# State-space convolution as shifted products on TensorE, and a token mixer without loops

**Trace summary.** The page is one execution under the profiler, slowest core; times in us unless marked ns, Lnnn a source line. Parts: engine busy times, 40 slices in busy tenths (PEclk is TensorE's granted clock), DMA queues, the critical chain, the costliest instruction groups (busy, mean ns, idle before and its releaser), DMA issues.

```text
span 986.3 us, 15836 instructions
## 1 busy us (share of the span) xinstructions
PE 909.3 (92%) x5667; PEld 736.5 (75%) x5667; DVE 704.6 (71%) x1422; ACT 583.0 (59%) x1004; POOL 191.5 (19%) x192
## 2 busy tenths in 40 slices
PE   5998999989988978978999999999999999978798
PEld 4998778869976545546668887778779999943467
DVE  3897699858977786763455677776558998867661
ACT  5886788657745443323127888888478777535330
POOL 3001122000013475632100121220000000027700
PEclk9999999999999997878999999999999999979999
DMA  9930343100000000010003111120000000040001
GB/s 193 213 63 1 102 161 107 44 1 1 2 1 1 1 1 1 1 27 18 1 1 113 64 65 64 65 86 34 1 2 1 2 1 2 1 168 0 1 1 44
DMA packets 29706, 40.74 MB, mean 41 GB/s; under 512 B 4704, under 2 KB 25840, under 8 KB 27312
## 3 DMA queue, kind: packets, MB, share of 16 engines
q1 hardware_dynamic: 21312, 31.38, 9.8%
q0 software_dynamic: 8320, 8.39, 5.2%
HBM read 46.97 MB, written 1.18 MB: 49 GB/s over the span
## 4 chain that ended last, share of the span: by engine, by line
PE 71%; DVE 13%; issue 6%; POOL 4%; ACT 3%; DMA 2%; DVEq 0%; POOLq 0%; SPq 0%; ACTq 0%
PE ps L719 25%; PE ps L452 22%; PE ps L1431 4%; PE ps L321 3%; DMA adjT<-in_adjT 2%; PE ps L1677 1%; DVE h_parts L847 1%; POOL big L1749 1%; PE ps L426 1%; DVE stats L275 1%; PE ps L1073 1%; PE ps L329 1%; DVE big L1281 1%; PE ps L749 1%; PE ps L745 1%
## 5 line engine op out<-in xcount | busy, mean ns | idle before, releaser
L452 PE MATMUL ps<-G,big 128*128 128x129 f32 x2048 | 234.6, 275 | 2.7 <-DVE big L578 2.6
L452 PEld LDWEIGHTS ps<-G,big 128*128 128x128 f32 x2048 | 231.1, 192 | 4.2 <-DVE big L578 3.5
L578 DVE SCALAR_TENSOR_TENSOR big<-big,F,adjT 128x512 f32<-128x512 f32 x256 | 184.3, 747 | 29.6 <-PE ps L452 7.8
L514 ACT ACTIVATE big<-ps,KF 128x512 f32<-128x512 f32 x256 | 157.9, 703 | 17.8 <-DVE big L578 14.4
L719 PE MATMUL ps<-h_parts,w_parts 128*128 128x512 f32 x576 | 163.4, 393 | 2.8 <-DVE h_parts L847 2.7
L719 PE MATMUL ps<-hT_parts,w_parts 128*128 128x512 f32 x576 | 164.1, 396 | 0.0
L847 DVE TENSOR_TENSOR h_parts<-big,h_parts 128x1024 fp32r<-128x1024 f32 x96 | 124.4, 1296 | 49.9 <-ACT h_parts L789 49.7
L784 ACT ACTIVATE big<-ps,b_T 128x512 f32<-128x512 f32 x192 | 131.4, 687 | 38.7 <-PE ps L719 38.6
L719 PEld LDWEIGHTS ps<-h_parts,w_parts 128*128 128x128 f32 x576 | 106.6, 188 | 30.0 <-DVE h_parts L847 5.9
L719 PEld LDWEIGHTS ps<-hT_parts,w_parts 128*128 128x128 f32 x576 | 109.8, 191 | 23.4
L789 ACT CAST h_parts<-big 128x1024 fp32r<-128x1024 f32 x96 | 100.8, 1050 | 4.6 <-ACT big L784 0.3
(11 more groups left out here) (303 smaller groups left out, 1196.8 us busy)
## 6 DMA issues: line engine op xcount, KB each, us to landing
big<-comb_L SPq DMA_DIRECT2D x16, 1024.0 KB, 4.8
adjT<-in_adjT POOLq DMA_DIRECT2D x8, 1024.0 KB, 31.0
expert_in<-in_L_ffn_W SPq DMA_DIRECT2D x16, 256.0 KB, 5.0
adjT<-in_L_hyinT SPq DMA_DIRECT2D x1, 2336.0 KB, 10.0
expert_in<-in_L_ffn_W SPq DMA_DIRECT2D x16, 128.0 KB, 4.5
x<-in_x SPq DMA_DIRECT2D x4, 256.0 KB, 4.7
adjT<-in_L_hyoutT SPq DMA_DIRECT2D x1, 1024.0 KB, 5.8
out<-x SPq DMA_DIRECT2D x4, 256.0 KB, 2.3
```

What stands on the lines that cost most here:

```text
L452: mm = pe.matmul(ps[:, b0 + i // 2, i % 2 * VC:(i % 2 + 1) * VC], PR[:, j % SLOTS, i * P:(i + 1) * P], G[:, sign, j, :], start=(j == 0 and ...
L514: act.activation(scaled[:, j % AHEAD, :], ps[:, 6 + k % 2, :], ACT.Identity, bias=0.0, scale=KF[:, sign, j:j + 1]).then_inc(S("scaled"), 1)
L578: dve.scalar_tensor_tensor(PR[:, j % SLOTS, :], scaled[:, j % AHEAD, :], F[:, sign, j:j + 1], adjT[:, j, c * 512:(c + 1) * 512], ALU.min i ...
```

**Timings so far.**

- time, median of 3: 987.42 us (984.93 to 990.68)
- profiled execution: 988.26 us, span 986.3 us
- busy over the span: TensorE 909.3 us, VectorE 704.6, ScalarE 583.0, GpSimd 191.5
- 287 to 318 us (state-space block, up to its first chunk): TensorE 25.39 us of 31, VectorE 23.44, ScalarE 19.41, GpSimd 10.71
- 879 to 930 us (tiles of the token mixer): TensorE 42.44 us of 51, VectorE 35.30, ScalarE 21.79, GpSimd 37.44

**Reference program.**

```python
# state-space block
zxbcdt = x @ W_in
z, xBC, dt = jnp.split(zxbcdt, [D_INNER, D_INNER + CONV_DIM], axis=-1)
xp = jnp.pad(xBC, ((0, 0), (D_CONV - 1, 0), (0, 0)))                      # D_CONV = 4
conv = conv_b + sum((xp[:, k:k + L, :] * conv_w[:, k] for k in range(D_CONV)))
xBC = jax.nn.silu(conv)
...
Y = (Y_diag + Y_off + xh * D[:, None]).reshape(Bsz, L, D_INNER)            # xh * D is the skip term
Y = Y * jax.nn.silu(z)
```

**Modification.** The four convolution taps are multiplied into W_in beforehand (w_taps, on GpSimd), and a part of the convolution is four products with hT shifted by 0 to 3 columns, accumulated in PSUM; ScalarE reads the half and the tanh from there. The skip term is a product with a diagonal of D, accumulated in the same bank as the chunk's output. The step sizes dt get 16 small products of their own, the gate rows are put between the first convolution parts, and warming products become fewer. In the token mixer the loop is written out, logits have four banks and exponentials three buffers, the staging copies go, and the set-up of the weights moves into the attention before it; the additions and the normalization of that attention's last quarter move the other way, between the mixer's tiles.

```diff
 def conv_in(g, q):            # TensorE
     if g is not FIRST:
         on_chunk(pe, g, "m_rows", 3)
-        pe.wait_ge(S("m_conv_seed"), g * NQ + (NQ + q))
-        pe.sem_inc(S("seen"), 1)
+        pe.wait_ge(S("m_conv_tanh"), g * NQ + (NQ + q))
+    elif q == 2:
+        pe.wait_ge(S("m_conv_tanh"), 1)
     _, c0, w = PARTS[q]
-    pe.matmul(ps[0:w, conv_bank(g, q), :], win_x[:, c0:c0 + w], hT[:, bass.ts(g + 1, 512)],
-              start=True, stop=True).then_inc(S("m_conv_in"), 1)
+    at = (g + 1) * 512
+    for k in range(HALO, -1, -1):
+        early = HALO - k if g is FIRST else 0
+        mm = pe.matmul(ps[0:w, conv_bank(g, q), early:512], w_taps[:, k, c0:c0 + w],
+                       hT[:, at + k - HALO + early:at + k - HALO + 512], start=(k == HALO), stop=(k == 0),
+                       skip_group_check=True)
+    mm.then_inc(S("m_conv_in"), 1)
...
-    warm(pe, 6, 42 if g is FIRST else 26)
+    if g is FIRST:
+        pe.wait_ge(S("m_conv_tanh"), 2)
+    warm(pe, 6, 20 if g is FIRST else 8)
...
     for h in range(NH):
-        mm = pe.matmul(ps[:, i % 2, h * HD:(h + 1) * HD], mixm[:, i % 2, h * P:(h + 1) * P],
-                       x_dt[:, i % 2, h * HD:(h + 1) * HD], start=True, stop=True)
+        pe.matmul(ps[:, i % 2, h * HD:(h + 1) * HD], mixm[:, i % 2, h * P:(h + 1) * P],
+                  x_dt[:, i % 2, h * HD:(h + 1) * HD], start=False, stop=False, skip_group_check=True)
+    for q in range(2):
+        mm = pe.matmul(ps[:, i % 2, q * P:(q + 1) * P], conv_x[g % 2][:, q, i * P:(i + 1) * P],
+                       skip_diag[:, q, :], start=False, stop=True, skip_group_check=True)
     mm.then_inc(S("m_y_parts"), 1)
...
-def seed(g, q): ...            # ScalarE: copy to conv_raw, first tap
-def tanh(g, q): ...
+def conv_halves(g, q):
+    _, c0, w = PARTS[q]
+    if g is not FIRST:
+        act.wait_ge(S("m_conv"), g * 4 + (q + 1 if q < 2 else 4))
+    act.wait_ge(S("m_conv_in"), g * NQ + (NQ + q + 1))
+    bank = conv_bank(g, q)
+    act.activation(conv[0:w, q, :], ps[0:w, bank, :], ACT.Identity, bias=conv_b[0:w, q:q + 1], scale=0.5)\
+        .then_inc(S("m_conv_half"), 1)
+    act.activation(conv_tanh[0:w, q, :], ps[0:w, bank, :], ACT.Tanh, bias=conv_b[0:w, q:q + 1], scale=0.5)\
+        .then_inc(S("m_conv_tanh"), 1)
...
-    pool.tensor_tensor(x_skip[:, i % 2, :].rearrange("p (h d) -> p h d", h=NH), x3,     # GpSimd
-                       small_in[:, 2, :].unsqueeze(2).to_broadcast([P, NH, HD]), ALU.mult)\
-        .then_inc(S("m_x_skip"), 1)
...
-def tap(g, q, k): ...          # VectorE: three taps a part
-    dve.tensor_tensor(y_b[:, :], y_b[:, :], x_skip[:, b, :], ALU.add).then_inc(S("m_y_skip"), 1)
...
 # the last attention (L3), TensorE, before its first segment
-warm(pe, 0, 12)
+if L == "L3":
+    slice_weights_tensor(pe)
+else:
+    warm(pe, 0, 12)
...
+            if L == "L3" and k == SEG0[L] and j in (4, 7, 10):   # VectorE, first segment
+                slice_weights_vector(dve, (j - 4) // 3)
...
 # the token mixer, TensorE
-logits(0, 0)
-logits(0, 1)
-warm(pe, 3, 26)
-slice_groups(pe, body)
+pe.wait_ge(S("att_pos"), NG)
+for i in range(3):
+    logits(i)
+hT_ready(pe, n, NG - 2)
+for w in range(0, SI, 256):
+    pe.matmul(ps[:, 4, w:w + 256], zeros[:, 0:P], zeros[:, 0:256], start=(w == 0), stop=False,
+              skip_group_check=True)
+pe.wait_ge(S("att_neg"), NG)
+warm(pe, 2, 26)
+for i in range(NT):
+    if i == 7:
+        norm_tensor(pe, n, NG - 1, 5)
+    if i + 3 < NT:
+        logits(i + 3)
+    on_tile(pe, "s_sw", i)
+    pe.matmul(ps[:, 4, :], h_all[:, i, :], s_sw[:, i % 3, :], start=False, stop=False,
+              skip_group_check=True).then_inc(S("s_A"), 1)
+    on_tile(pe, "s_swT", i - 2)
+    for k in range(4):
+        mm = pe.transpose(ps[:, 2 + i % 2, k * P:(k + 1) * P], s_sw[:, i % 3, k * P:(k + 1) * P],
+                          ident[:, :])
+    mm.then_inc(S("s_turned"), 1)
...
+for i in range(NT):            # the token mixer, VectorE
+    if i + 2 < NT and i:
+        centred(i + 2)
+    b = i % 2
+    on_tile(dve, "s_exped", i)
+    on_tile(dve, "s_rec", i - 2)
+    dve.tensor_reduce(s_sum[:, b, :], by_head(s_exp[:, i % 3, :]), AX.X, ALU.add)\
+        .then_inc(S("s_summed"), 1)
+    on_tile(dve, "s_summed", i)
+    on_tile(dve, "s_sw", i - 2)
+    dve.reciprocal(s_rec[:, b, :], s_sum[:, b, :]).then_inc(S("s_rec"), 1)
+    if i == 0:
+        centred(2)
+        add_rows(dve, "L3", NG - 1)
+    if i == 1:
+        add_negative(dve, "L3", NG - 1)
+    if i == 3:
+        norm_stats(dve, n, NG - 1)
+    if i == 5:
+        norm_vector(dve, n, NG - 1)
...
+for i in range(NT):            # the token mixer, GpSimd
+    if i == 5:
+        norm_pool(pool, n, NG - 1)
+    on_tile(pool, "s_rec", i)
+    on_tile(pool, "s_turned", i - 3)
+    if i >= 3:
+        pool.wait_ge(S("s_acc"), max(1, i - 3))
+    pool.tensor_tensor(by_head(s_sw[:, i % 3, :]), by_head(s_exp[:, i % 3, :]),
+                       heads8(s_rec[:, i % 2, :], P, SG), ALU.mult).then_inc(S("s_sw"), 1)
+    if i:
+        on_tile(pool, "s_sw", i)
+        if i > 1:
+            pool.wait_ge(S("s_acc"), i - 1)
+        pool.tensor_tensor(s_acc, s_sw[:, 0, :] if i == 1 else s_acc, s_sw[:, i % 3, :], ALU.add)\
+            .then_inc(S("s_acc"), 1)
```

More of the change, by code:

```diff
@@ L160, in program @@
         state = part(2 * DI, 64).rearrange("p (b n) -> p b n", b=2)
+        w_taps = part(4 * 384).rearrange("p (k c) -> p k c", k=4)
+        skip_diag = part(2 * P).rearrange("p (q c) -> p q c", q=2)
+        conv_x = [expert_in[:, 0:1024].rearrange("p (q n) -> p q n", q=2), part(1024).rearrange("p (q n) -> p q n", q=2)]
         Gf = G[:, :, :, :].rearrange("p s i c -> p (s i c)")
@@ L278, in norm_stats, with rooted_by_pool @@
                 dve.bn_aggr(mean_var[:, i, :], stats[:, i, :]).then_inc(S("mean_var"), 1)
+        def rooted_by_pool(n, c):
+            return n == 4 or n == 7 and c == NG - 1
         def norm_pool(pool, n, c):
@@ L455, in gat_tensor @@
                     mm.then_inc(S("weights_used"), 1)
+            if L == "L3":
+                return
             if L == "L0":
@@ L462, in gat_tensor, with exponential @@
                 gates(pe, 0, n + 1, NG - 1, 4 + (NG - 1) % 2)
+        def exponential(act, L, c):
+            if L == "L1":
+                return
+            act.wait_ge(S("att"), {"L0": 0, "L3": 2 * NG}[L] + c + 1)
+            act.activation(elu[:, c % 2, :, :], att[:, c % 2, :, :], ACT.Exp).then_inc(S("elu"), 1)
         def gat_scalar(act, L, n):
@@ L527, in gat_scalar @@
                             hT_high(act, n + 1, turned)
-            if L != "L3":
-                norm_turned(act, n + 1, NG - 2, 4 + (NG - 2) % 2)
+            if L == "L3":
+                return
+            norm_turned(act, n + 1, NG - 2, 4 + (NG - 2) % 2)
             if L == "L0":
                 hT_high(act, n + 1, NG - 2)
-            exponential(NG - 1)
+            exponential(act, L, NG - 1)
             norm_std(act, n + 1, NG - 1)
@@ L537, in gat_scalar, with add_rows, add_negative @@
                 hT_high(act, n + 1, NG - 1)
+        def add_rows(dve, L, c):
+            tiles = slice(4 * c, 4 * c + 4)
+            at = {"L0": 0, "L1": NG, "L3": 2 * NG}[L] + c + 1
+            dve.wait_ge(S("att"), at)
+            if L == "L1":
+                dve.tensor_tensor(x[:, tiles, :], x[:, tiles, :], att[:, c % 2, :, :], ALU.add)\
+                    .then_inc(S("x_updates"), 1)
+            else:
+                dve.scalar_tensor_tensor(x[:, tiles, :], att[:, c % 2, :, :], 0.0, x[:, tiles, :],
+                                         ALU.max, ALU.add).then_inc(S("elu_sum"), 1)
+        def add_negative(dve, L, c):
+            if L == "L1":
+                return
+            tiles = slice(4 * c, 4 * c + 4)
+            at = {"L0": 0, "L3": NG}[L] + c + 1
+            dve.wait_ge(S("elu"), at)
+            dve.wait_ge(S("elu_sum"), at)
+            dve.scalar_tensor_tensor(x[:, tiles, :], elu[:, c % 2, :, :], 1.0, x[:, tiles, :],
+                                     ALU.min, ALU.add).then_inc(S("x_updates"), 1)
         def gat_vector(dve, L, n):
@@ L600, in attend @@
                         .then_inc(S("att"), 1)
[L602 to L623, removed]
             segments = gat_segments(L)
@@ L643, in gat_vector @@
             attend(*segments[-1])
-            add_rows(NG - 1)
+            if L == "L3":
+                return
+            add_rows(dve, L, NG - 1)
             if L == "L0":
                 gate_sums(dve, 0, NG - 2, 4 + NG % 2)
-            add_negative(NG - 1)
+            add_negative(dve, L, NG - 1)
             norm_stats(dve, n + 1, NG - 1)
@@ L972, in conv_bank @@
         def conv_bank(g, q):
-            return q if g is FIRST else 5
+            return 6 if g is FIRST and q == 1 else 5
         def mamba_groups(eng, body):
@@ L980, in mamba_tensor, with gate_rows @@
         def mamba_tensor(pe, n):
-            pe.wait_ge(S("mamba_loaded"), 16 * 10)
```

(193 more changed lines are left out.)

239 lines of the change are left out of this document (59 added, 180 removed).

**After the run.** The kernel now needs 1.4% more time.

The changed kernel takes 1000.87 us (1000.27 to 1002.03) beside 987.83 us before: a ratio of 1.0137, 95% interval 1.0115 to 1.0159. It is 13 us slower; 965 us, 950 to 980, was forecast.

What follows compares the result with a forecast made beforehand. The mixer was taken as held by two-deep buffers and its lead, the state-space limit as moving to TensorE. Gains of about 20 us (mixer) and 2 us (state-space) gave 987.4 - 22 = 965 us, range 950 to 980.

Steps and rivals of the forecast that it cites:

- little is won: State-space chunks: TensorE's work at full clock rises from 91 to 115 us and becomes the limit, in 123 us; gain 2 us.
- 20 us were forecast: Token mixer's total gain: 16 us from a shorter lead plus 4 us from the tile loop, all on the path.
- The lead ahead of the first tile: Token mixer: without weight set-up, staging copies and last-quarter normalization, the lead shrinks from 22 us to about 6.
- Deeper buffers: Mixer loop: pace falls from 3.1 to 2.6-2.8 us a tile, some 6 us less, 2 to 3 taken back by normalization.
- The strongest way to the other side: TensorE keeps waits and lower clock, state-space loop costs 25 us more, mixer gives only 12: 1000 us; slower overall 0.04.

**Why the prediction was wrong.**

**Main cause: the state-space convolution went from VectorE to TensorE, which already had the most work in that block.** With the convolution alone put back on VectorE, and everything else of the change kept, the kernel takes 980.2 us instead of 1000.9, and instead of 987.8 before: the convolution on TensorE, with the preparation of its taps, costs about 20 us and turns a change that gains 7 or 8 us into one that loses 13. Each of its 12 parts (a third of the channels for a quarter of the rows) is eight instructions of 0.43 us at full clock instead of two, 3.44 us instead of 0.86, and 12 x 2.58 = 31 us more stand in TensorE's queue. TensorE was busy 132 of the block's 157 us before, is busy 158 of 170 after, and is back at 129 of 151 without them. The 36 vector operations that went, 31 us on VectorE, had for the most part lain beside other work: on the chain of waits they stood for 9.5 us, and the products that came in their place stand for 46, where those of before stood for 6.6.

The Trainium skill, "Perfetto Trace Analysis", section "Identifying the Most-Contended Engine", tells readers to improve the engine of the highest occupancy first; it warns that for TensorE the busy share alone doesn't measure how near that engine is to its peak. The trace agrees with the first: of the block's engines before, TensorE had the most (132 us; VectorE 119), and moving work to it made the block longer.

**The step that failed.** The prediction saw the load: it reckoned 91 us of TensorE work at full clock in the block's chunks, 115 after, and held that against the 123 us that the stretch then took, so that "little is won", 2 us. The load was about right: 123.92 us busy at a granted clock of 0.92 is an estimated 114. The fault is what it was compared with. Work at full clock fits a stretch only if the engine has neither waits nor half-clock time, and it kept both. Reckoned from busy time and granted clock, 24 us of work came to the chunks; idle time fell from 20 to 10 us and the time lost to the lower clock from 17 to 10, so 17 of the 24 found room. The chunks take 134 us where they took 127 (up to the next layer's first product). Most of the idle time that is left lies in the last quarter, which has no convolution left to fill the waits.

The stretch of the block ahead of the chunks was left out of the sum altogether: there TensorE's busy time goes from 25.09 to 34.38 us, with 6.4 us of 16 small products for dt in a row and the first three convolution parts, its granted clock from 1.00 to 0.86, and the stretch from 31 to 35 us. The preparation of the taps, with 2 us, had no price either. In place of the 2 us forecast as a gain, the state-space part of the change costs 16.5 us (1000.9 us with it, 984.4 without).

**The mixer: 20 us were forecast and 3.5 came.** This is nearly as large a part of the miss. With the changes in the last attention and the mixer alone the kernel takes 984.4 us.
- The lead ahead of the first tile was to fall from 22 us to 6. It fell to 9.7: right in kind, 4 us short.
- The set-up of the mixer's weights, moved into the attention, was given no price. The attention is 8.9 us longer with it. TensorE is held 6.7 us, where before 12 warming products (products with zeros) filled a wait, so that the attention's first products start 9.8 us behind the scores' extremes instead of 4.9. These 16 products then take 3.74 us instead of 2.02, at a granted clock of 0.50 instead of 1.00. And VectorE, with the set-up's vector work between its own, is late with the weights for a while: the chain of waits is on it from 765.1 to 772.9 us, where before it stayed on TensorE. With the set-up put back behind the attention the kernel takes the same 1000 us: what the mixer's lead gains, the attention pays.
- Deeper buffers were to bring the pace from 3.1 to 2.7 us a tile. It stayed at 3.1. The buffers were not the limit; the order in the queues was. The reciprocal of tile i stands on VectorE behind the maximum of tile i+2, whose logits stand on TensorE behind the slice product of tile i-2, which waits for GpSimd's product of tile i-2: a ring of about 6.1 us over two tiles. The kernel before had a ring of the same length (6.1 us from GpSimd's product at 903.10 us to the second behind it, at 909.20). With the logits one tile earlier in TensorE's order, three lines changed, the last tiles go at 2.37 us and the kernel takes 995.8 us; the intervals of the two kernels just touch.

**What held.** The strongest way to the other side was named, with 1000 us: TensorE, with three more products a part, keeps its waits and its lower clock, and the mixer gives less. Its direction is what happened, but that its number was met is luck: it was made of 25 us lost in the loop over the chunks and 12 won in the mixer, and measured were 7.5 us in that loop (16.5 for the whole state-space part) and 3.5. The prediction gave 10 chances in 100 to all that is not faster.

**What stays open.** The layers ahead of the state-space block and those between it and the last attention are 5.4 us longer in the changed kernel's profile. About 2 us of it are the preparation of the taps on GpSimd, which falls on VectorE's normalization (below). The rest lies at the ends of the two mixture-of-experts layers, where the granted clock was lower in the changed kernel's profile (0.74 from 190 to 210 us; 0.91 before). It differs from one profile to the next: over the six kernels the first of these layers ends between 200.2 and 205.1 us, latest with the mixer's change alone, and no run separates the cause.

**What to carry to other kernels.**

Before moving work to another engine, compare the two engines' work in that very stretch, and compare it with what the stretch leaves after waits and half-clock time, not with its length; 39 us of VectorE time were freed here for 26 of TensorE's, and the kernel became slower. Ask first how much of the work to be moved lies on the chain of waits; here it was 9.5 of 31 us. Work that is put under a busy stage is hidden only if every engine that it uses has room there; otherwise it is moved. A loop whose pace does not change with deeper buffers, and in which no engine is busy throughout, may have a ring through the queues' order, as this one had: follow one tile's last result back to the earlier tile that it waited for, and count the tiles in the ring.

**Not expected of the hardware.**

Two kinds of VectorE's operations stretched while GpSimd multiplied the taps into the projection, in the layer ahead of the block. Changed kernel, in the order of time:

```profile
206.04 0.16 DVE L305 SCALAR_TENSOR_TENSOR shift<-mean_var,rstd 128x4 f32<-128x4 f32 x1
206.12 0.60 DVE L309 TENSOR_SCALAR big<-x,mean_var,rstd 128x128 f32<-128x128 f32 x2
...
207.72 3.85 POOL L1989 TENSOR_TENSOR big<-big,win_x 128x384 f32<-128x384 f32 x4 [35.54 <-DMA big<-in_L_conv_taps]
207.87 0.86 DVE L305 SCALAR_TENSOR_TENSOR shift<-mean_var,rstd 128x4 f32<-128x4 f32 x1
208.65 2.04 DVE L309 TENSOR_SCALAR big<-x,mean_var,rstd 128x128 f32<-128x128 f32 x2
...
210.62 0.86 DVE L273 BATCH_NORM_STATS2 stats<-x 128x6 f32<-128x128 f32 x4
```

An operation on 4 numbers a partition took 0.86 us beside GpSimd's products and 0.16 just before them; two on 128 numbers took 2.04 us and 0.60. Not every operation stretched: the four of the statistics at 210.62, beside the last of the products, took 0.86 us, as they had at 206.63 without them. GpSimd's four products, of 0.96 us each, thus cost the chain about 2 us of VectorE time, in a place far from the stage that they serve. The other profiles agree: from the last addition of that mixture-of-experts layer to hT ahead of the block it is 84.5 to 84.6 us in the three kernels without the preparation, and 86.4 to 86.6 in the three with it. The Trainium skill, "SBUF — State Buffer", section "Terms", says that these two engines share a pair of ports which is locked for a whole instruction, the other one blocking; the rows of these two kinds agree, as each of the stretched operations (0.86 and 1.02 us) lasts about as long as one of GpSimd's (0.96).
